# First sweep of a graph kernel: scaled features as two f32r halves in SBUF and in the table, and two f32r products for each f32 product

### What is the reference?

```python
deg = segment_sum(ones_like(src), src)
deg_inv_sqrt = where(deg > 0, rsqrt(deg), 0)
norm = deg_inv_sqrt[src] * deg_inv_sqrt[dst]
h = x @ weight
out = segment_sum(norm[:, None] * h[src], dst) + bias
x = layernorm(x + out)
# second layer: w_ij = mlp(edge_attr_64) + mlp(edge_attr_32),
# alpha = (q[dst] * w_ij * k[src]) summed by head, times the edge's weight,
# out = segment_sum(alpha * v[src], dst); x = layernorm(x + out)
```

### What was edited?

`xs_sb` holds two f32r tensors for each block, the scaled value rounded to f32r (half 0) and the f32 value minus half 0 (half 1). A table row holds both, 256 numbers in place of 128. ScalarE and VectorE make half 0 (16 blocks and 9), VectorE makes half 1 in 25 instructions. The one-hot tiles and `counts` are f32r too. Each f32 product of `sum1` and of `sum_span` becomes two f32r products that add into the same PSUM region. The table is stored in four parts, each after its blocks' half 1 is made. Several buffers move: `xs_sb` and `check` lie under `arena`, `gath1` under `late`, `counts` under `count`. The second sweep's `sum2` reads the one-hot tiles as f32, as before.

```diff
-    XS_DVE = 0, NB * 3 // 10, NB * 6 // 10
-    XS_ACT = NB * 6 // 10, NB * 8 // 10, NB
+    XS_DVE = NB * 9 // 25
+    XS_PARTS = XS_DVE, NB * 15 // 25, NB * 20 // 25, NB
-        xs_d = nc.dram_tensor("xs_d", (NP, D), F32).ap()
+        xs_d = nc.dram_tensor("xs_d", (NP, 2 * D), F32).ap()
+        xs_sb, check = under(("xs_sb", [P, NB, 2, D], F32R), ("check", [P, COLS + 2 * DENSE], F32))
         arena = sb("arena", [P, RING2 * TILES * 2 * D])
+        counts, = under(("counts", [P, 2, NB, WIDE], F32R))
...
+        gath1, = under(("gath1", [P, 4, TILES, 2, D], F32R))
-        onehot = sb("onehot", [P, 2, 2 * TILES, WIN])
+        onehot = sb("onehot", [P, 2, 2 * TILES, WIN], F32R)
...
-                    pool.indirect_dma_start(gath[:, k, t * width:(t + 1) * width], None, table,
+                    pool.indirect_dma_start(gath[:, k, t, :], None, table,
...
-            for b in range(XS_ACT[0], NB):
-                act.activation(xs_sb[:, b, :], x_raw[:, b, :], ACT.Copy, scale=dinv[:, b:b + 1]).then_inc(s_xsa, 1)
+            for b in range(XS_DVE, NB):
+                act.activation(xs_sb[:, b, 0, :], x_raw[:, b, :], ACT.Copy, scale=dinv[:, b:b + 1]).then_inc(s_xsa, 1)
...
+            first = 0
+            for stop in XS_PARTS:
+                act.wait_ge(s_pre, PRE.lo + stop)
+                act.dma_start(xs_rows[:, first:stop, :],
+                              xs_sb[:, first:stop, :, :].rearrange("p b j f -> p b (j f)").bitcast(F32)).then_inc(s_xs, 16)
+                first = stop
...
                     for t in range(TILES):
-                        mm = add_tile(gath1[:, k, t * D:(t + 1) * D], b, j * TILES + t)
+                        add_tile(gath1[:, k, t, 0, :], onehot[:, b, :, :], j * TILES + t, stop=False)
+                        mm = add_tile(gath1[:, k, t, 1, :], onehot[:, b, :, :], j * TILES + t, start=False)
...
                 for h in range(NB):
-                    mm = pe.matmul(span_ps, xs_sb[:, h, :], counts[:, k.slot(2), h, :], start=(h == 0),
-                                   stop=(h == NB - 1), skip_group_check=True)
+                    own = counts[:, k.slot(2), h, :]
+                    pe.matmul(span_ps, xs_sb[:, h, 0, :], own, start=(h == 0), stop=False, skip_group_check=True)
+                    mm = pe.matmul(span_ps, xs_sb[:, h, 1, :], own, start=False, stop=(h == NB - 1),
+                                   skip_group_check=True)
...
-            for j in range(2):
-                own = slice(XS_DVE[j], XS_DVE[j + 1])
-                v = pre(dve.tensor_tensor(xs_sb[:, own, :], x_raw[:, own, :],
-                                          dinv[:, own].unsqueeze(2).to_broadcast([P, own.stop - own.start, D]),
-                                          ALU.mult))
-                assert v == PRE.xs + j, v
+            v = pre(dve.tensor_tensor(xs_sb[:, 0:XS_DVE, 0, :], x_raw[:, 0:XS_DVE, :],
+                                      dinv[:, 0:XS_DVE].unsqueeze(2).to_broadcast([P, XS_DVE, D]), ALU.mult))
+            assert v == PRE.lo, v
+            pre_wait(v)
+            for b in range(NB):
+                if b >= XS_DVE:
+                    dve.wait_ge(s_xsa, b - XS_DVE + 1)
+                pre(dve.scalar_tensor_tensor(out=xs_sb[:, b, 1, :], in0=x_raw[:, b, :], scalar=dinv[:, b:b + 1],
+                                             in1=xs_sb[:, b, 0, :].bitcast(F32), op0=ALU.mult, op1=ALU.subtract))
```

More of the change, by code:

```diff
@@ L162, in sb, with under @@
             return ctx.enter_context(nc.sbuf_tensor(name, shape, dt))
+        def under(*tensors):
+            with ExitStack() as early:
+                return [early.enter_context(nc.sbuf_tensor(name, shape, dt)) for name, shape, dt in tensors]
         def sem(name):
@@ L179, in build @@
         nodes = sb("nodes", [P, NB, D])
+        xs_sb, check = under(("xs_sb", [P, NB, 2, D], F32R), ("check", [P, COLS + 2 * DENSE], F32))
         arena = sb("arena", [P, RING2 * TILES * 2 * D])
+        counts, = under(("counts", [P, 2, NB, WIDE], F32R))
+        check = check[:, :]
         count = sb("count", [P, 2 * NB * WIDE])
-        late = sb("late", [P, 3 * 2 * GE + GE])
+        gath1, = under(("gath1", [P, 4, TILES, 2, D], F32R))
+        late = sb("late", [P, 4 * TILES * 2 * D])
         idx = sb("idx", [P, 4, 2 * TILES], I32)
-        onehot = sb("onehot", [P, 2, 2 * TILES, WIN])
+        onehot = sb("onehot", [P, 2, 2 * TILES, WIN], F32R)
         qwin = sb("qwin", [P, 2, D], BF16)
@@ L273, in build @@
         base_bi, to = part_i(late, to, PAIRS)
[L275 to L280, removed]
+        src_i = nodes[:, :, :].rearrange("p b f -> p (b f)")[:, 0:COLS].bitcast(I32)
         dig_i, _ = part_i(arena, 0, 2 * COLS)
@@ L289, in build @@
         gath2 = arena[:, :].rearrange("p (k f) -> p k f", k=RING2)
-        counts = count[:, :].rearrange("p (k h w) -> p k h w", k=2, h=NB)
+        gath2_rows = arena[:, :].rearrange("p (k t f) -> p k t f", k=RING2, t=TILES)
+        gath1_rows = gath1[:, :, :, :, :].rearrange("p k t j f -> p k t (j f)").bitcast(F32)
         x_t, to = part(count, 0, 2 * CHUNK * P)
@@ L612, in _ @@
             pool.wait_ge(s_const, 10)
-            pool.memset(count[:, :], 0.0).then_inc(s_fill, 1)
+            pool.memset(counts[:, :, :, :].bitcast(F32), 0.0).then_inc(s_fill, 1)
             done = [0]
@@ L693, in _, with gather @@
             pool.wait_ge(s_xs, 64)
-            def gather(pair, j, s_idx, s_gath, gath, table, width):
+            def gather(pair, j, s_idx, s_gath, gath, table):
                 k = pair.sub(2, j, 2 * pair.total).slot(len(s_gath))
@@ L707, in sweep1 @@
                         pool.wait_ge(s_sum1, (s - 2).tick + 1)
-                    gather(s, j, s_idx1, s_gath1, gath1, xs_d, D)
+                    gather(s, j, s_idx1, s_gath1, gath1_rows, xs_d)
             def sweep2(s):
@@ L716, in sweep2 @@
                             pool.wait_ge(s_msg, (group - RING2).tick + 1)
-                        gather(pair, j, s_idx2, s_gath2, gath2, kv_d, 2 * D)
+                        gather(pair, j, s_idx2, s_gath2, gath2_rows, kv_d)
             def start_over(s_gath, groups, s_again):
@@ L832, in clear_counts @@
                 own = counts[:, k.slot(2), :, :]
-                act.activation(own, own, ACT.Copy, scale=0.0).then_inc(s_zero, 1)
+                act.activation(own, own.bitcast(F32), ACT.Copy, scale=0.0).then_inc(s_zero, 1)
             with act.Fori(0, n_pass1) as p:
@@ L983, in layer2, with add_tile @@
                     mm.then_inc(mlp.s_w, 1)
-            def add_tile(rows, b, k):
+            def add_tile(rows, hots, k, start=True, stop=True):
                 first = k if k + 2 < 2 * TILES else k - 2
@@ L990, in add_tile @@
                 return pe.matmul(bank[7][:, at:at + 3 * WIN], rows,
-                                 onehot[:, b, first:first + 3, :].rearrange("p t n -> p (t n)"), start=(k == 0),
-                                 stop=(k == 2 * TILES - 1), skip_group_check=True)
+                                 hots[:, first:first + 3, :].rearrange("p t n -> p (t n)"), start=(start and k == 0),
+                                 stop=(stop and k == 2 * TILES - 1), skip_group_check=True)
             def sum1(s):
@@ L1123, in sum2 @@
                 for t in range(TILES):
-                    mm = add_tile(msg[:, j, t, :], pair.slot(2), j * TILES + t)
+                    mm = add_tile(msg[:, j, t, :], onehot[:, pair.slot(2), :, :].bitcast(F32), j * TILES + t)
                 mm.then_inc(s_sum2, 1)
@@ L1363, in add_counts @@
                 here = counts[:, span.slot(2), :, ds(offset, NARROW)]
-                dve.tensor_tensor(here, here, count_ps[j % 2][:, t * KEYS:(t + 1) * KEYS].rearrange("p (h w) -> p h w", h=NB),
+                dve.tensor_tensor(here, here.bitcast(F32), count_ps[j % 2][:, t * KEYS:(t + 1) * KEYS].rearrange("p (h w) -> p h w", h=NB),
                                   ALU.add).then_inc(s_add, 1)
@@ L1646 @@
     dinv = 20
-    xs = 21
+    lo = 21
 class SET:
```

### What did one profiled run look like?

One profiled execution on the slowest core, in us unless ns is written; L12 is line 12 of the kernel. 1 busy time (PEld: TensorE's weight loads), 2 busy tenths in 40 slices (PEclk: granted clock), 3 DMA queues, 4 the chain that ended last, 5 costly groups with the idle time before them and its releaser, 6 DMA issues.

```text
span 1838.8 us, 45034 instructions
## 1 busy us (share of the span) xinstructions
PE 1591.1 (87%) x12982; PEld 1478.1 (80%) x12982; DVE 1344.0 (73%) x3260; ACT 922.2 (50%) x1393; POOL 1349.0 (73%) x1260
## 2 busy tenths in 40 slices
PE   3358999999998977898999998999999998889995
PEld 3248888888888867898989888888988888889884
DVE  8886676777767466786778776877777777768776
ACT  0054545555555374554655555555555555545563
POOL 6767777777777607777777777777777777777771
PEclk9999999999999988999999999999999999999996
DMA  3033333333333265666655666655656556556663
GB/s 96 13 110 103 100 98 99 106 99 107 105 100 103 70 171 156 168 173 171 174 169 163 176 172 174 170 167 165 167 166 179 165 167 163 168 164 176 176 169 103
DMA packets 177667, 259.29 MB, mean 141 GB/s; under 512 B 80700, under 2 KB 91766, under 8 KB 177445
## 3 DMA queue, kind: packets, MB, share of 16 engines
q0 software_dynamic: 51840, 132.72, 26.0%
q1 hardware_dynamic: 120016, 120.99, 23.6%
q10 hardware_dynamic: 5716, 4.55, 0.8%
HBM read 235.32 MB, written 22.79 MB: 140 GB/s over the span
## 4 chain that ended last, share of the span: by engine, by line
POOL 51%; issue 21%; PE 10%; DMA 7%; DVE 6%; SPq 2%; POOLq 1%; ACT 1%; DVEq 1%; ACTq 0%
POOL arena L699 49%; PE bank L980 4%; PE bank L990 2%; DMA arena<-kv_d,idx 2%; PE bank L1023 2%; DMA arena<-xs_d,idx 2%; POOL tile_f L634 1%; DMA late<-in_dst_row 1%; DVE arena L1215 1%; DMA xraw<-in_sph_t 1%; PE bank L962 1%; POOLq L716 1%; DVE red L1525 1%; DVE late L1540 1%; DVE stats L1428 0%
## 5 line engine op out<-in xcount | busy, mean ns | idle before, releaser
L699 POOL DMA_INDIRECT arena<-kv_d,idx x808 | 869.6, 1076 | 264.5 <-issue 258.4
L980 PEld LDWEIGHTS bank<-w,hid 128*128 128x128 f32 x6464 | 797.4, 197 | 21.9
L980 PE MATMUL bank<-w,hid 128*128 128x128 f32 x6464 | 804.3, 280 | 0.0
L803 ACT ACTIVATE hid<-bank,b 128x512 f32<-128x512 f32 x808 | 495.8, 683 | 321.1 <-PE bank L964 311.8
L699 POOL DMA_INDIRECT arena<-xs_d,idx x408 | 409.9, 1005 | 134.5 <-issue 131.1
L962 PE MATMUL bank<-xsplit,w_hi 128*128 128x512 f32 x808 | 350.7, 445 | 113.9 <-ACT hid L803 85.7
L795 ACT ACTIVATE xsplit<-xraw 64x1024 fp32r<-64x1024 f32 x202 | 212.3, 1052 | 275.3 <-DMA xraw<-in_sph_t 260.5
L962 PEld LDWEIGHTS bank<-xsplit,w_hi 128*128 128x128 f32 x808 | 157.6, 195 | 148.1 <-ACT hid L803 94.8
L1332 DVE TENSOR_TENSOR xsplit<-xraw,xsplit 64x1024 fp32r<-64x1024 f32 x202 | 246.9, 1223 | 7.5 <-ACT xsplit L795 1.3
L1364 DVE TENSOR_TENSOR count<-count,bank 128x200 f32 x400 | 144.7, 362 | 128.8 <-issue 62.8
L990 PE MATMUL bank<-onehot,late 128*128 128x126 f32 x1616 | 215.2, 282 | 5.9 <-DVE late L1540 3.2
(11 more groups left out here) (147 smaller groups left out, 1316.2 us busy)
## 6 DMA issues: line engine op xcount, KB each, us to landing
late<-relrow_d SPq DMA_DIRECT2D x103, 256.0 KB
xraw<-in_rad_t SPq DMA_DIRECT2D x205, 128.0 KB
xraw<-in_sph_t SPq DMA_DIRECT2D x410, 64.0 KB
w_sb<-w_d SPq DMA_DIRECT2D x52, 256.0 KB, 3.8
w_d<-w_sb SPq DMA_DIRECT2D x51, 256.0 KB
arena<-kv_d,idx POOLq DMA_INDIRECT x808
arena<-xs_d,idx POOLq DMA_INDIRECT x408
qwin<-q_d SPq DMA_DIRECT2D x101, 31.5 KB
```

The costliest lines, as they stand in the source:

```text
L699: pool.indirect_dma_start(gath[:, k, t * width:(t + 1) * width], None, table, bass.IndirectOffsetOnAxis(ap=idx[:, pair.slot(4), j * TILES ...
L803: act.activation(hid[:, s.slot(2), c, :], hid_ps[s.sub(4, c, 4 * s.total).slot(len(hid_ps))][:, :], ACT.Silu, bias=b0[:, c:c + 1]).then_in ...
L980: mm = pe.matmul(w_ps[:, t * D:(t + 1) * D], hid[:, b, c, t * P:(t + 1) * P], w1[:, c, :], start=False, stop=(c == 3), skip_group_check=True)
```

### What were the times without the change?

| | |
|---|---|
| time, median of 3 runs (lowest to highest) | 1835.17 us (1831.64 to 1842.57) |
| profiled execution, its own time | 1840.56 us |
| profiled execution, span | 1838.8 us |
| busy over the span: PE, PEld, DVE, ACT, POOL | 1591.1, 1478.1, 1344.0, 922.2, 1349.0 us |
| stretch 150 to 400 us (first sweep): PE, DVE, ACT, POOL busy | 229.29, 176.01, 128.43, 191.59 us of 250 |
| same stretch: granted clock, DMA share, GB/s | 0.98, 0.36, 102 |
| stretch 650 to 1800 us (second sweep): PE, POOL busy | 1046.88, 869.08 us of 1150 |
| same stretch: granted clock, DMA share, GB/s | 0.96, 0.61, 169 |

### Did it help?

Slower: a run takes 0.70% more time than it did.

The changed kernel took 1848.88 us, the median of 12 runs (1845.38 to 1852.35), against 1834.76 us (1829.53 to 1846.17) for the kernel before: 1.0070 times, 95% interval 1.0051 to 1.0088, so about 13 us slower (9 to 16). The profiled execution of the changed kernel took 1848.78 us, just its median; that of the kernel before took 1840.56 us, 5.8 us over its median, so the two traces show only 8.1 us of the difference (spans 1846.9 and 1838.8 us).

What follows compares the result with a forecast made beforehand. The prediction took GpSimd's unbroken gathers, not TensorE, to bound the first sweep. From 1835 us it added 6 for the later first gather, took off 2 for the last span sum and added 10 for longer rows: 1849 us, range 1829 to 1885.

Steps and rivals of the forecast that it cites:

- the start, forecast 6 us later: Before the first sweep: 25 more VectorE instructions and double the store were estimated to put the first gather 6 us later.
- a pair costs what the f32 product did: First sweep on TensorE: 200 to 300 ns estimated for two f32r products, near the old 263 and 254 ns.
- 395 ns for an f32r product of 512 columns: MLP products: 75.4/191 us taken as price of 512 columns, scaled by columns to about 97 ns for 126.
- The allowance for the weights: Each short f32r product must bring its own weights, so 100 to 150 ns was estimated instead of about 97 ns.
- 10 us for longer rows inside the sweep: First-sweep gathers: rows as long as the second sweep's could cost 31 us more over 408 gathers; a third counted, 10 us.
- GpSimd sets the pace: First sweep: gathers and issue gaps fill 485 of 488 us, so TensorE time saved inside it buys almost nothing.
- The total of 1849 us: Whole kernel: 1835 + 6 - 2 + 10 = 1849 us, range 1829 to 1885 us; slower by over 0.5% given 0.56.
- the 2 us expected back at the sweep's end: End of the first sweep: the faster last span sum may return 2 us.

### Why was the prediction right, and where it was wrong?

**The main cause is the late start of the first sweep.** Making the second half (25 VectorE instructions, 6.65 us) and storing a table of twice the bytes put the first gather at 110.75 us in place of 103.99, 6.8 us of the 13 us (9 to 16) by which the changed kernel is slower. GpSimd issues gathers from there on with hardly a pause, so nothing takes the delay back. With both halves made but a table of the first half alone the first gather came 4.1 us earlier than in the changed kernel, and the kernel took 1841.5 us, 8 us less by its ratio (2 to 13). The kernels by the time of the first gather:

| kernel | first gather, us | idle at the loop's turns, us | last span sum, us | from the last gather to the first product behind the sweep, us | ratio to before |
|---|---|---|---|---|---|
| before | 103.99 | 4.2 to 4.8 | 6.23 | 8.1 | 1 |
| before, VectorE's code moved on by 24 instructions | 103.88 | 6.8 to 7.1 | 8.38, lower clock | 11.1 | 1.0044 |
| pairs alone, no second half | 103.93 | 4.3 to 4.7 | 8.85, lower clock | 12.7 | 1.0020 |
| second half made, table and rows of 512 bytes | 106.65 | 6.7 to 7.1 | 5.64 | 9.1 | 1.0028 |
| changed kernel | 110.75 | 7.0 to 7.8 | 5.65 | 8.9 | 1.0070 |
| changed, VectorE's code moved on by 40 | 110.73 | 4.7 to 4.9 | 10.74, lower clock | 14.0 | 1.0072 |
| changed, f32 products in place of pairs | 110.74 | 6.9 to 7.5 | 7.90, lower clock | 10.2 | 1.0083 |
| changed, both halves stored, one gathered | 112.41 | 6.5 to 7.1 | 10.74, lower clock | 13.8 | 1.0086 |

All columns but the last are from one trace each; "lower clock" marks the last span sums that ran wholly or in part at TensorE's lower clock. The ratios rise with the first gather, with one exception: the kernel before with its code moved on, which has something else, told below. The differences of the ratios are somewhat larger than the delays: from the narrow to the wide table 8 us for 4.1 us of delay, within what the intervals allow.

**Right: the start, forecast 6 us later.** It was 6.8 us. The sum named its two parts, more VectorE work and more bytes to store. The kernel with the second half made but not stored shows 2.7 us for the first (106.65 us), and the store takes the other 4.1 us.

**Right: a pair costs what the f32 product did.** The forecast was 200 to 300 ns a pair, 100 to 150 ns a product, and it measured 267 ns for a gathered tile (f32 263 ns) and, from the 50 starts between 313.42 and 318.94 us, 5.52/49 = 113 ns an f32r product of 144 columns, 225 ns a pair (f32 254 ns by busy time). With one f32 product of the first half put back for each pair (the second half left out of the sums) and all else as changed the kernel took 1851.94 us, no less than with the pairs. A number on the way to the forecast was misread: 395 ns for an f32r product of 512 columns is busy time in which neighbours overlap. In the kernel before they start 0.23 us apart (322.38, 322.61, 322.83 us), so that by columns alone 126 would take 57 ns and not 97. The allowance for the weights covered the error.

**Wrong: 10 us for longer rows inside the sweep.** The prediction read the second sweep's 1076 ns a gather against 1000 ns as a price of the row's length. The first sweep's gathers of 1,024 bytes took 989 ns. With both halves stored but only 512 bytes gathered the kernel took 1852.23 us, no less than with all gathered; allowing for its later start, the intervals leave room for a price of some 4 us at most. The step compared two sweeps that differ in more than the length of a row.

**In its place: a stop that stood in no term of the sum.** At each turn of the first sweep's loop VectorE idles for nothing that the profile shows, 4.2 to 4.8 us before and 7.0 to 7.8 us after. With 24 idle instructions ahead of the unchanged program the stops were 6.8 to 7.1 us and the kernel took 1845.71 us, 8 us more (5 to 11), with the first gather where it was. Behind such a stop TensorE waits for VectorE and the gathers pause, which took 7.4 us out of GpSimd's stream in the changed kernel and 8.8 us in that one. The moved code causes the longer stop (the change itself puts 24 more VectorE instructions ahead of the loop); the bytes do not, for it stayed at 6.7 to 7.1 us with half the bytes stored and gathered. In the traces the stop goes with the packets of an instruction queue (the profile does not say whose). Inside the stop at the second turn there is one in each of the microseconds that begin at 310 and 312 in the kernel before, at 314, 317 and 319 in the changed kernel, at 311, 313 and 316 in the unchanged one with 24 instructions more, and at 314 and 317 in the changed one with 40 more. In the kernel before a third one comes too, at 316, but VectorE has gone on by then (313.73 us). Two packets go with the short stop, three with the long one, at this turn in all eight traces. This agrees with the Trainium skill, Runtime: NRT & Kernel Launch, section Instruction fetch mechanics: instructions come in blocks, and a taken branch whose target is not at hand makes the engine wait for a fetch of it. That it takes a third block where the target stands near the end of its block is my reading; no run shows addresses.

**Open: how much of the 13 us that stop is.** Three comparisons price it, and they do not agree well. Put into the kernel before it went with 8 us more (5 to 11). Taken out of the changed kernel, by 40 more instructions ahead, it gave nothing: 1849.66 us, ratio 1.0072 (1.0046 to 1.0098), although the pauses of the gathers were gone and the last gather of the sweep came 5.3 us earlier. And the kernel with the second half made, table and rows of 512 bytes, which has the long stop, took only 0.08% more than the pairs alone with the short one, 1.5 us, no more than its first gather is later (2.7 us). The last two are uncertain by 6 us each. The remaining 6 us of the 13 are thus not shared out between the stop, the pairs (4 us more when alone, -0.2 to 7.5) and an effect of the delay beyond its own length.

**What blurs it: the clock in the sweep's last span sum.** Where that sum ran at the upper clock, 8.1 to 9.1 us passed from the last gather to the first product behind the sweep, and where it ran at the lower one 10.2 to 14.0 us. With 40 more instructions ahead of the changed kernel it took 10.74 us in place of 5.65, which used up what the gathers had gained. It was so in five of eight traces, with pairs and with f32 products, with long stops and with short ones, and each kernel has one trace. So the traces do not tell how often it happens in each kernel, and it can move a single execution by as much as the stop or the pairs.

**Half right: GpSimd sets the pace.** It does for most of the sweep. But the sweep's end is TensorE's. In the changed kernel its last span sum, the last products of the edge MLP and those of the last gathered tiles run without a break from 641.10 to 652.26 us, while the last gather starts at 644.59 us. There the price of TensorE's work and its clock are paid in full.

The total of 1849 us was met by luck: 10 us too many for the rows stood against some 6 us too few for what the sum did not price, and the 2 us expected back at the sweep's end were not seen (51.9 us from the last gather to the second sweep's first, 51.7 before).

### What carries over to other kernels?

Work put ahead of a stage that one engine paces is paid in full, as the 6.8 us were here, so price the preparation of a new data format, its store above all, before the products that it serves. Do not take the price of an operand's size from another stage where more than the size differs; here a run with half the bytes gathered settled it. When the number of instructions before a loop changes, compare the idle time at the loop's turns, because the same loop can stop longer, 7 us in place of 4.5 here, for no reason in the source.

### What was not expected of the hardware?

- Twenty-four idle one-column fills in VectorE's idle time at the start made the kernel 0.44% slower (0.26 to 0.62%), with stops of about 7 us in place of 4.5 us at four loop turns.
- An f32r product of 144 columns starts every 113 ns, while those of 512 columns start every 0.23 us (302.91, 303.14, 303.37 us). The short one thus costs half of one with 3.6 times the columns, and one of 126 columns as much as one of 144: 16 of them take 1.98 us, some 114 ns from start to start.
- A span sum of 50 f32r products takes 5.64 us at the upper clock (twelve of the thirteen of the changed kernel 5.62 to 5.65 us), but one that begins at the lower clock can stay there to its end, though TensorE has no idle time in it: the last one took 10.74 us (granted 0.50) with VectorE's code moved on by 40, and as long with both halves stored and one gathered. With the pairs alone the clock fell 2 us into the last sum, which took 8.85 us. The f32 form took 6.15 us at the upper clock, and 8.38 and 7.90 us where the last one ran in part at the lower one (24 instructions more ahead of the kernel before; f32 products put back).
- With the pairs TensorE's mean granted clock is lower in the first sweep: 0.96 for the changed kernel and for the pairs alone, 0.98 before and 0.99 with f32 products put back (112 to 645 us). Over whole executions it was 0.953 to 0.960 for the pairs alone against 0.959 to 0.969 for the kernel before on the same chip. In the changed kernel the clock was low after a pause of TensorE: after 2.80 us idle the 16 products of a unit took 3.30 us (granted 0.56 from 325.81 to 329.10 us), against 1.98 us elsewhere. A span sum in pairs is 0.5 us shorter than in f32 form, yet TensorE's busy time from 112 to 645 us is 483.9 us in the changed kernel and 482.2 us with f32 products put back. I put that down to the lower clock; no run tests it by itself.
